# VectorE's chunk work spread over steps, DFT steps in pairs, and a PSUM bank moved from the conv to the depthwise stage

**Profile.** One profiled execution on the slowest core, in us unless ns is written; L12 is line 12 of the kernel. 1 busy time (PEld: TensorE's weight loads), 2 busy tenths in 40 slices (PEclk: granted clock), 3 DMA queues, 4 the chain that ended last, 5 costly groups with the idle time before them and its releaser, 6 DMA issues.

```text
span 1967.2 us, 39601 instructions
## 1 busy us (share of the span) xinstructions
PE 1762.6 (90%) x14208; PEld 1472.1 (75%) x14208; DVE 1231.1 (63%) x2833; ACT 874.1 (44%) x1954; POOL 638.7 (32%) x683
## 2 busy tenths in 40 slices
PE   0398999999898999989999898999989999999997
PEld 0396877878777787877878787787877878788865
DVE  7757567574765757466574756757476574757563
ACT  2214536254352635436264443625535263444555
POOL 2324334152432414234141432414233241433221
PEclk9899999999999999999999999999999999999989
DMA  6121223323223332222324222332322323222232
GB/s 120 24 49 46 59 56 79 67 62 70 57 59 59 81 72 57 64 52 72 61 70 82 49 54 57 77 71 62 67 51 66 61 72 80 52 53 51 66 73 68
DMA packets 219803, 125.30 MB, mean 64 GB/s; under 512 B 118744, under 2 KB 217432, under 8 KB 217432
## 3 DMA queue, kind: packets, MB, share of 16 engines
q1 hardware_dynamic: 219608, 122.76, 28.5%
HBM read 23.59 MB, written 18.87 MB: 22 GB/s over the span
## 4 chain that ended last, share of the span: by engine, by line
PE 46%; issue 21%; POOL 15%; DVE 9%; ACT 5%; DMA 1%; SPq 0%; POOLq 0%; DVEq 0%; ACTq 0%
PE conv_ps L805 19%; POOL yg L412 9%; PE dw_ps L893 8%; PE inv_ps L828 6%; PE two_ps L818 3%; POOL x_lo L396 3%; PE two_ps L855 3%; DVE st L604 2%; PE inv_ps L855 2%; ACT yg L478 2%; PE two_ps L868 2%; ACT z L473 2%; PE inv_ps L878 2%; POOL xt L387 2%; ACT pix L483 1%
## 5 line engine op out<-in xcount | busy, mean ns | idle before, releaser
L805 PE MATMUL conv_ps<-x_hi,taps_lo 128*128 128x288 f32 x1728 | 571.6, 331 | 0.0
L805 PE MATMUL conv_ps<-x_hi,taps_hi 128*128 128x288 f32 x1728 | 542.1, 314 | 21.1 <-DVE taps_lo L763 21.1
L805 PE MATMUL conv_ps<-x_lo,taps_hi 128*128 128x288 f32 x1728 | 549.4, 318 | 0.0
L412 POOL TENSOR_TENSOR yg<-yg,fft_col 80x576 f32<-80x576 f32 x256 | 300.4, 1173 | 553.3 <-ACT yg L478 553.1
L473 ACT ACTIVATE z<-inv_ps 64x288 f32<-64x288 f32 (+2 forms) x768 | 302.8, 394 | 216.5 <-PE inv_ps L878 202.0
L709 DVE COPY z<-inv_ps 64x288 f32<-64x288 f32 (+2 forms) x768 | 331.0, 431 | 82.8 <-PE inv_ps L878 66.6
L805 PEld LDWEIGHTS conv_ps<-x_hi,taps_hi 128*128 128x128 f32 x1728 | 334.5, 194 | 53.6 <-issue 27.2
L805 PEld LDWEIGHTS conv_ps<-x_hi,taps_lo 128*128 128x128 f32 x1728 | 333.3, 193 | 31.4 <-issue 24.2
L805 PEld LDWEIGHTS conv_ps<-x_lo,taps_hi 128*128 128x128 f32 x1728 | 333.8, 193 | 26.4 <-issue 24.5
L699 DVE TENSOR_TENSOR yg<-two_ps,fft_col 80x288 f32<-80x288 f32 x512 | 208.9, 448 | 188.8 <-PE two_ps L868 187.6
L396 POOL TENSOR_TENSOR x_lo<-xt,x_hi 128x288 fp32r<-128x288 f32 x192 | 153.6, 800 | 434.4 <-ACT x_hi L444 434.4
(11 more groups left out here) (108 smaller groups left out, 1829.0 us busy)
## 6 DMA issues: line engine op xcount, KB each, us to landing
zside<-z SPq DMA_DIRECT2D x768, 78.0 KB, 2.8
x<-in_x_dram SPq DMA_DIRECT2D x64, 288.0 KB, 5.7
xb<-x SPq DMA_DIRECT2D x256, 72.0 KB, 2.1
out_dram<-xb SPq DMA_DIRECT2D x64, 288.0 KB, 4.3
dw<-in_dw_taps_dram SPq DMA_DIRECT2D x4, 1024.0 KB, 15.1
wout<-in_w_out_dram SPq DMA_DIRECT2D x8, 4.0 KB, 1.9
zside<-in_c_grid_dram SPq DMA_DIRECT2D x1, 121.5 KB, 2.2
xb<-in_l_weight_dram SPq DMA_DIRECT2D x4, 12.0 KB, 1.7
```

What stands on the lines that cost most here:

```text
L412: pool.tensor_tensor(spectrum[0:NFR, m % YRING], spectrum[0:NFR, m % YRING], fft2_col[0:NFR, GC * m:GC * (m + 1)].unsqueeze(2).broadcast_t ...
L805: done = mm(conv_ps[a % CONV_BANKS][:, 0:CN], taps[:, j, dx, :], data[:, j, :, dx:dx + W], start=(i == 0), stop=(i == MACS - 1))
```

**Timings so far.**

| | before |
|---|---|
| median of 3 runs (range) | 1973.57 us (1971.85 to 1974.59) |
| profiled execution, own time | 1969.43 us |
| its span | 1967.2 us |
| mean granted TensorE clock | 0.971 |
| TensorE matmul busy | 1762.6 us (90%) |
| VectorE busy | 1231.1 us (63%) |
| ScalarE busy | 874.1 us (44%) |
| GpSimd busy | 638.7 us (32%) |
| scale of a spectrum group, VectorE | 2 x 448 ns |
| its gelu, ScalarE | 684 ns |
| its second weighting, GpSimd | 1173 ns |

**Task.**

```python
def _L0_conv_ref(x, weight, bias):
    w = _gaussian_kernels(weight, K)            # 9x9
    out = jax.lax.conv_general_dilated(x, w, window_strides=(1, 1), padding=[(PAD, PAD), (PAD, PAD)], ...)
    return out + bias[None, :, None, None]
def _L1_conv_ref(x, w_in, b_in, fft1, fft2, w_dw, b_dw, w_out, b_out):
    x = _conv2d(x, w_in, b_in)
    xp = x.reshape(B, C2, Hp, PATCH, Wp, PATCH).transpose(0, 1, 2, 4, 3, 5)
    f = jnp.fft.rfft2(xp.astype(jnp.float32)) * fft1
    y = jax.nn.gelu(jnp.concatenate([f.real, f.imag], axis=1), approximate=False)
    yr, yi = jnp.split(y, 2, axis=1)
    f2 = jax.lax.complex(yr, yi) * fft2
    xp = jnp.fft.irfft2(f2, s=(PATCH, PATCH))
    x = xp.transpose(0, 1, 2, 4, 3, 5).reshape(B, C2, H, W)
    x = _conv2d(x, w_dw, b_dw, groups=C2, pad=3)
    x = jax.nn.gelu(x, approximate=False)
    return _conv2d(x, w_out, b_out)
...
x = x + _L0_conv_ref(_gn(x), L0_conv_weight, L0_conv_bias)      # _gn: group norm, 16 groups
x = x + _L1_conv_ref(_gn(x), L1_conv_w_in, ...)
```

**Patch.** The pass has 40 steps, with the depthwise stage from step 24. VectorE's addition of a chunk is cut in two halves, the second in the step after the chunk's end; the preparation of a later chunk comes one step behind it (three where a new half image begins), with normalise, lean and GpSimd's first mixes in steps of their own. The group means of the next image's norm are taken in steps 17 and 19, not 15 and 18. From step 18 to 33 TensorE does the spectral work of two steps together: conv of the even step, forward, two inverse, two depthwise, the second forward, then conv of the odd step. The conv has two banks and the depthwise stage two. ScalarE does the depthwise gelu ahead of the spectral gelu. The first loads of the next image wait for the taps' Gaussians only.

```diff
-CONV_BANKS = 3
+CONV_BANKS = 2
-STEPS = 41
-WIN_STEP, DFT_STEP, IDFT_STEP, DW_STEP = 9, 18, 20, 25
+STEPS = 40
+WIN_STEP, DFT_STEP, IDFT_STEP, DW_STEP = 9, 18, 20, 24
...
+FINISH = {a: n for n in range(STEPS) for a in finished(n)}
+SPLIT = []
+for _a in range(ACCS):
+    SPLIT.append(min(STEPS - 1, max([FINISH[_a] + (1 if (_a + AHEAD) % PARTS else 3), *SPLIT[-1:]])))
...
-        dw_ps = ps("dw_ps")
-        stat_ps = dw_ps[:, 2 * NPATCH:2 * NPATCH + 4]
+        dw_ps = [ps("dw_ps0"), ps("dw_ps1")]
+        stat_ps = dw_ps[0][:, 2 * NPATCH:2 * NPATCH + 4]
...
         def ahead(it, n, conv, prep):
+            return [t for a in range(ACCS) if conv and SPLIT[a] == n for t in target(it, a, prep)]
+        def new_chunks(it, n, conv, prep):
+            return [(i, t // PARTS) for a in range(ACCS) if conv and FINISH[a] == n for i, t in target(it, a, prep) if t % PARTS == 0]
...
-            sp.wait_ge(taps_ready, PARTS)
+            sp.wait_ge(gauss_ready, 1)
...
# GpSimd, one_pass
+                    for i, s in new_chunks(it, n - 2, conv, prep):
+                        mix_inner(i, s)
                     for i, a in ahead(it, n, conv, prep):
                         transform(i, a)
                         split_low(i, a)
...
# VectorE, add_product (for each part j)
-                    for e in range(M4):
+                    for e in (2 * half, 2 * half + 1):
...
# VectorE, one_pass
+                    if n % 2:
+                        to_z(last, n, spectral)
+                    scale_spectrum(last, n, spectral)
+                    if n % 2 == 0:
+                        to_z(last, n, spectral)
                     if prep and STATS_STEP - 2 <= n <= STATS_STEP:
                         first = 2 * (n - STATS_STEP + 2)
                         stats1(it + 1, 1 - parity, range(first, first + 2))
-                    if prep and n == STATS_STEP + 3:
+                    if prep and n == STATS_STEP + 5:
                         group_var(gn1, 0, it + 1, gmean1, diff1, var1)
                     if prep and n == STATS_STEP + 7:
                         group_eps(gn1, 0, it + 1, gvar1, veps1)
+                    if prep and n == STATS_STEP + 8:
                         group_norm(gn1, it + 1, rstd1, norm1)
                         dve.wait_ge(norm1, it + 2)
+                    for a in (finished(n - 1) if conv and n else ()):
+                        add_product(it, parity, a, 1)
                     for i, a in ahead(it, n, conv, prep):
-                        if a % PARTS == 0:
-                            normalise(i, parity if i is it else 1 - parity, a // PARTS)
-                            lean(i, a // PARTS)
                         if a % PARTS >= POOL_PARTS:
                             transform(i, a)
+                    for i, s in new_chunks(it, n - 1, conv, prep):
+                        lean(i, s)
                     for a in (finished(n) if conv else ()):
-                        add_product(it, parity, a)
+                        add_product(it, parity, a, 0)
+                    for i, s in new_chunks(it, n, conv, prep):
+                        normalise(i, parity if i is it else 1 - parity, s)
...
# TensorE, depthwise (else as before)
+                    if m >= 2:
+                        pe.wait_ge(gelu2, 2 * GROUPS * last + 2 * (m - 1))
...
# TensorE, one_pass
-                    mid = (lo + hi) // 2
+                    paired = DFT_STEP <= n < DFT_STEP + GROUPS
+                    mid = (lo + hi) // 2 if not paired else lo if n % 2 else hi
...
+                    if spectral and paired and n % 2 == 0:
+                        forward(last, n)
+                        inverse(last, n)
+                        inverse(last, n + 1)
+                        depthwise(last, n)
+                        depthwise(last, n + 1)
+                        forward(last, n + 1)
+                    if spectral and not paired:
+                        inverse(last, n)
+                        depthwise(last, n)
...
-                    if prep and n == STATS_STEP + 2:
+                    if prep and n == STATS_STEP + 4:
                         group_mean(gn1[:, 0:1], 0, mean1, it + 2, gmean1)
-                    if prep and n == STATS_STEP + 5:
+                    if prep and n == STATS_STEP + 6:
                         group_mean(gn1[:, 4:5], 1, var1, it + 2, gvar1)
```

More of the change, by code:

```diff
@@ L86, in finished @@
     return range(CONV_TO[n] // MACS, CONV_TO[n + 1] // MACS)
-assert PARTS * (CHUNKS - 1) - AHEAD in [a for n in range(STATS_STEP + 7) for a in finished(n)]
-assert ACCS - AHEAD in [a for n in range(STATS_STEP + 7, STEPS) for a in finished(n)]
+FINISH = {a: n for n in range(STEPS) for a in finished(n)}
+SPLIT = []
+for _a in range(ACCS):
+    SPLIT.append(min(STEPS - 1, max([FINISH[_a] + (1 if (_a + AHEAD) % PARTS else 3), *SPLIT[-1:]])))
+assert PARTS * (CHUNKS - 1) - AHEAD in [a for n in range(STATS_STEP + 8) for a in finished(n)]
+assert ACCS - 1 in finished(STEPS - 1)
+assert ACCS - AHEAD in [a for n in range(STATS_STEP + 8, STEPS) for a in finished(n)]
 GN_EPS = 1e-5
@@ L224, in in_slot, with target @@
             return len(range(j % ZPAIRS, GROUPS // 2, ZPAIRS)) * last + j // ZPAIRS + 1
+        def target(it, a, prep):
+            if a + AHEAD < ACCS:
+                return [(it, a + AHEAD)]
+            return [(it + 1, a + AHEAD - ACCS)] if prep else []
         def ahead(it, n, conv, prep):
[L228 to L234, removed]
+            return [t for a in range(ACCS) if conv and SPLIT[a] == n for t in target(it, a, prep)]
+        def new_chunks(it, n, conv, prep):
+            return [(i, t // PARTS) for a in range(ACCS) if conv and FINISH[a] == n for i, t in target(it, a, prep) if t % PARTS == 0]
         block = ctx.enter_context(nc.Block())
@@ L368, in _, with mix_inner @@
             pool.memset(minus_half[:, :], -0.5).then_inc(zeroed, 1)
+            def mix_inner(i, s):
+                d = input_blocks()
+                pool.wait_ge(xn_ready, CHUNKS * i + s + 1)
+                pool.wait_ge(bordered, BORDERS * i + (1 if s == 0 else BORDERS))
+                if s or not isinstance(i, int) or i > 0:
+                    pool.wait_ge(xt_dve, DVE_PARTS * (CHUNKS * i + s))
+                pool.tensor_tensor(mix[:, 2], d[4], d[2], ALU.subtract).then_inc(mixed, 1)
+                pool.tensor_tensor(mix[:, 3], d[3], d[1], ALU.subtract).then_inc(mixed, 1)
             def transform(i, a):
@@ L373, in transform @@
                 d = input_blocks()
[L374 to L381, removed]
+                near, far = (mix[:, e] for e in range(2))
                 if j < POOL_PARTS:
@@ L422, in _ @@
             inverse_std(gn1, veps1, rstd1, 0)
+            mix_inner(0, 0)
             for a in range(AHEAD):
@@ L473, in one_pass @@
                             nc.scalar.activation(to, pixels, ACT.Copy).then_inc(z_odd, 1)
+                    m = n - DW_STEP
+                    if spectral and 0 <= m < GROUPS:
+                        act.wait_ge(dw_done, GROUPS * last + m + 1)
+                        for a in range(2):
+                            nc.scalar.activation(pix[:, 2 * m + a, :], dw_ps[m % 2][:, NPATCH * a:NPATCH * (a + 1)], ACT.Gelu,
+                                                 bias=bdw_col[:, 2 * m + a:2 * m + a + 1]).then_inc(gelu2, 1)
                     m = n - DFT_STEP
@@ L478, in one_pass @@
                         nc.scalar.activation(spectrum[0:NFR, m % YRING], spectrum[0:NFR, m % YRING], ACT.Gelu).then_inc(gelu1, 1)
[L479 to L484, removed]
                     for i, a in ahead(it, n, conv, prep):
@@ L640, in transform, with add_product @@
                 v.scalar_tensor_tensor(xt[:, a % 2, :, :], left, scale, right, ALU.mult, ALU.add).then_inc(xt_dve, 1)
-            def add_product(it, parity, a):
+            def add_product(it, parity, a, half):
                 s, j = divmod(a, PARTS)
-                dve.wait_ge(conv_done, ACCS * it + a + 1)
+                if half == 0:
+                    dve.wait_ge(conv_done, ACCS * it + a + 1)
                 product = conv_ps[a % CONV_BANKS][:, 0:CN].rearrange("p (k w) -> p k w", w=W)
@@ L649, in add_product @@
                 halves = mine.rearrange("p (k e o) w -> p o k e w", e=2, o=2)
-                if j:
+                if j and half == 0:
                     dve.wait_ge(x1_ready, added(it, a - 1))
                 if j == 0:
-                    for e in range(M4):
+                    for e in (2 * half, 2 * half + 1):
                         v.scalar_tensor_tensor(every[:, :, e], product, l0_bias_col[:, :], every[:, :, e],
@@ L657, in add_product @@
                     twice = product.unsqueeze(2).broadcast_to([P, CP, 2, W])
-                    v.tensor_tensor(halves[:, 0], halves[:, 0], twice, ALU.add).then_inc(x1_ready, 1)
-                    v.tensor_tensor(halves[:, 1], halves[:, 1], twice, ALU.subtract).then_inc(x1_ready, 1)
+                    mine = halves[:, half]
```

(76 more changed lines are left out.)

**Estimate beforehand.** TensorE was taken to bound the kernel, busy 1762.6 of 1967.2 us. Terms of -70, -35, -24, +10 and +5 us sum to -114 us, giving 1865 us, range 1825 to 1915.

**Effect.** New time over old: 0.9752, so faster.

| | before | after |
|---|---|---|
| median (range) | 1974.08 us (1971.85 to 1974.99) | 1924.29 us (1920.32 to 1930.05) |
| ratio, 95% interval | | 0.9752 (0.9724 to 0.9779) |
| profiled execution, own time | 1969.43 us | 1930.05 us |
| its span | 1967.2 us | 1927.8 us |
| granted TensorE clock of that span | 0.971 | 0.964 |

The kernel became 2.5% faster, by some 49 us, where 109 us were forecast. The mean clock did not rise: it was 0.964 to 0.971 over the four executions after, and 0.962 to 0.973 over 21 executions of the kernel before. The profiled execution after is the slowest of its four, and the one before was faster than the runs beside it, so their spans differ by 39 us only.

What follows compares the result with a forecast made beforehand.

Steps and rivals of the forecast that it cites:

- the stall for the group mean: TensorE's waits for the next image's mean plus the slower clock behind them cost 117 us; asking two steps later saves 70.
- the pairing of spectral steps: Pairs halve changes between conv and spectral matmuls: 8 fewer per pass over 15 passes, at 0.2 us each, give -24 us.
- two conv banks: At the conv, two banks bring some +5 us of new waits for VectorE's delayed second halves of the additions.
- The waits for the scaled spectrum and the depthwise bank: TensorE's waits of 31.4 and 26.7 us there shrink through the second depthwise bank and the pairs: -35 of 58 us.
- The clock: TensorE's granted clock should mostly stay up if the remaining stalls are under 2 us each.
- The last passes, without conv: In the last spectral pass each pair waits for scale, gelu and weight of the group just transformed: +10 us.

**Why the prediction was wrong.**

The forecast was 1865 us (1825 to 1915); measured were 1924.29 us, so less than half of the forecast gain came. The gain that was expected from the stall for the group mean did come. It was then partly lost again to two new stalls of TensorE in each pass, 2.1 and 2.3 us long, and to the drops of its clock behind them. That is the main cause: doing the additions whole again took the first stall away and brought the kernel from 0.9752 to 0.9553 of the time before. With the preparation of a new half image also one step earlier, which split the second stall into shorter ones, it was 0.9488 (1868.52 us). That this is near the forecast of the change is chance: it still has 48.2 us of waits on GpSimd that the forecast lacks, against a larger gain in the matmuls. The step of the forecast that failed is the pairing of spectral steps together with two conv banks: it was priced at -24 us for the pairs and +5 us for the banks, with nothing for the pairs' last group; undoing the pairs alone made the changed kernel 41 us faster (0.9544).

1. The stall for the next image's mean, 4.5 us a pass with a slow clock behind it, was put down as 117 us, of which 70 would be saved. Right, and nearly in size. The two-step delay put alone into the kernel before saved 61 us (ratio 0.9692): 29 us of waits and 34 us of clock. The 117 us were somewhat too much. 4.5 us is a mean: 13 of the 15 stalls were 3.7 us and the first two 12.0 and 7.2. The 3.3 us of clock a pass were read behind one stall with a long drop (6.8 us); nine of the 13 regular ones had a drop of 3.4 us, and all 15 together lost 39 us, not 50. VectorE stayed late, as was said, and its lateness came back as 28.9 us of shorter waits at the windows and the first forward group.

2. The waits for the scaled spectrum and the depthwise bank were to shrink by 35 of 58 us. They did: 31.4 to 22.1 us and 26.7 us to nothing, 36 us together. The second depthwise bank is needed for that: with one depthwise bank and three for the conv the depthwise matmuls of the pairs waited 102.5 us, and the kernel was no faster than before (1.0033).

3. The two conv banks were given +5 us of waits. This is the first term that failed. The second half of an addition stands in the next step of VectorE's program, behind a copy of 1.35 us and a scaling of 0.82 us. It stands behind them without the pairs too; with the pairs TensorE does 16 conv matmuls in a row behind the pair and then needs the bank. It waits 2.1 us in 15 passes: 31 us, and behind 11 of 14 of these waits the clock fell for 3.4 us, another 19 us. Doing the additions whole gave 39 us back. With three banks and the halves kept this wait was gone, and with two banks and whole additions too, so it takes both. With the pairs undone it was 1.3 us, 19.0 us in all.

4. In the conv passes nothing was put down for the pairs' last forward group. It is done at the end of a pair and its scale, gelu and weighting have until the inverse groups behind the pairs. These waited 37.3 us (27.5 on ScalarE, 9.8 on GpSimd; 4.7 of it in the last spectral pass), and 8 of the 14 long ones were followed by a drop of the clock. Preparing a chunk one step earlier, so that ScalarE no longer met two in one step, only cut the wait in two and moved it onto GpSimd (39.1 us), with the time unchanged (0.9740 against 0.9752). With the pairs undone the inverse groups waited 14.8 us, all on GpSimd.

5. The clock was expected to stay up mostly if the stalls left were under 2 us each. The condition was not met, as the two new ones are longer. Between 150 and 1700 us of the changed kernel's span, 28 stalls of 2.1 to 2.3 us were followed by 19 drops to the half level, 3.4 or 6.8 us long; with the pairs undone 28 stalls of 0.8 to 1.3 us were followed by none, and in the kernel before all of the 13 stalls of 3.7 us that lie in that stretch were, and 3 of its 40 stalls of 0.8 to 1.3 us. So the clock cost as much as before in that stretch (39.3 us against 37.5), where the sum counted on some 30 us less (60% of 15 x 3.3 us). The Trainium skill ("TensorE: Matmul & The Clock Gate", section "HAM oscillation — how this bites in real kernels") describes a kernel whose matmul bursts are parted by waits and whose clock falls each time, and counts the slow time as lost by half. This trace agrees on the half: a granted clock of 0.50 from 957.8 to 961.0 us, behind a wait of 2.10 us.

6. The pairs were to save 24 us by fewer changes between conv and spectral matmuls. The term was too small, and the verdict on the pairs as a whole was still wrong. The timeline of the kernel before shows that a change costs at the entry of the spectral group, at its end and behind the first conv matmul (start us, duration us, instruction):

```profile
1002.78 0.41 PE L893 MATMUL dw_ps<-z,dw 128*64 128x144 f32 x4
1003.03 0.41 PE L893 MATMUL dw_ps<-zside,dw 96*64 96x144 f32 x4
1003.38 0.40 PE L805 MATMUL conv_ps<-x_hi,taps_hi 128*128 128x288 f32 x1
1003.61 0.30 PE L805 MATMUL conv_ps<-x_lo,taps_hi 128*128 128x288 f32 x1
...
1004.58 0.30 PE L805 MATMUL conv_ps<-x_hi,taps_lo 128*128 128x288 f32 x1
1004.81 0.72 PE L868 MATMUL two_ps<-patches,dft 64*80 64x288 f32 x4
```

From one row of four depthwise matmuls to the next it is 0.25 us, from the last to the conv 0.35, and from the first conv matmul to the second 0.23 instead of 0.14; the entry takes 0.23 instead of 0.14 as well. The extra is 0.10 + 0.09 + 0.09 = 0.28 us and not 0.2, so 8 x 15 x 0.28 = 34 us, an estimate. Less waits and clock, the kernels with and without pairs differ by 43 us. But the kernel without the pairs was the faster one, 0.9544 against 0.9752 of the time before: they gave 43 us of matmul time and took 41 us of waits and 52 us of clock.

7. The last passes, without conv, were given +10 us for the chain in each pair. From the last conv matmul to the end it was 99.5 us before (1867.7 to 1967.2) and 112.6 after (1815.2 to 1927.8): +13 us. The waits there grew by 8 us and the clock lost 10 us more, in part the same time. With the pairs undone it was 101.7 us, so it is the pairs that lengthen this end.

**What to carry to other kernels.**

A TensorE stall has two prices, the wait and the clock behind it. Waits that add up to the same time can cost very different amounts by how they are cut: here 61 us in stalls of 2.1 to 2.3 us brought 19 drops of the clock, and 28.9 us in pieces mostly of 0.8 to 1.1 us, in the kernel with only the means asked for later, brought two at most. Splitting a stall of 2.3 us into 0.84 and 1.48 us left the waits as they were and raised the mean clock of four executions from 0.967 to 0.975, though the ratios to the kernel before (0.9752 and 0.9740) do not tell the two kernels apart. When stages are grouped to save changes of matmul kind, write down for each result how long its chain through the other engines is, and how many matmuls now lie between its start and its use: the same kernel with the pairs undone was 41 us faster, though the pairs saved 43 us of matmul time. When a bank is taken away, look at where in the releasing engine's program the last reader stands, not only at how much work it is.

**What was not expected of the hardware.**

Stalls of only 2.1 us were followed by the half clock in most passes of the changed kernel (11 of 14 at the conv's wait), for 3.4 us, which loses another 1.7 us. Over all 28 stalls of 2.1 to 2.3 us between 150 and 1700 us, 61 us of waiting brought 38 us of clock lost behind it. Whether a given stall is followed by a drop differs between passes whose instructions are alike, and the profiled clock of the same kernel ranged from 0.964 to 0.971 over four executions (1930.05 to 1920.32 us).

Matmuls of the conv and of the spectral stages cost about 0.28 us more per change of kind and back than the same matmuls in a row, as the timeline of the kernel before has it at 1003 to 1005 us.
